# Carrying the edge stage's pairs of streams across the turn boundary, on one Trainium2 core

## The chip, the cores and the metric

The kernel runs on one core of one Trainium2 chip. The metric is device time in microseconds of one execution; three runs of the kernel before gave 1704.08, 1708.26 and 1710.77 us, median 1708.26. The engines are named as in the profile: PE (TensorE matmuls, PEld its weight loads), DVE (VectorE), ACT (ScalarE), POOL (GpSimd) and SP (SyncE). Each runs its own queue in order and they meet only through semaphores.

## The reference

The whole program is a graph attention over types of edges, an attention block, a state scan and a mixture of experts. The change touches the first of these alone, for 32 batch rows of 128 nodes with 128 channels, four iterations each:

```python
x_loc = ents                                   # x, (32, 128, 128)
x_ctx = broadcast(init_mem)
for t in range(4):
    xc = x_ctx * var_drop                      # mask
    pl, pc = lin(x_loc, w_pl), lin(xc, w_pc)
    x_joint = concat([x_loc, xc, pl * pc])
    q, k, v = lin(x_joint, w_q), lin(x_joint, w_k) * lin(cmd, w_pk), lin(x_joint, w_v) * lin(cmd, w_pv)
    for i in 1..4:                             # edge types, adj in 0..4
        s = (q @ w1[i])[:, :, None] + (k @ w2[i])[:, None, :]
        edge_score += where(adj == i, s, 0)
    e = where(edge_score > 0, edge_score, 0.2 * edge_score)
    prob = softmax(where(adj > 0, e, -9e15))
    message = prob @ v
    x_ctx = lin(concat([xc, message]), w_mu)
cond = lin(concat([x_loc, x_ctx]), w_cb)
```

`cond` (cond_tok in the kernel) is what the next stage reads.

## The kernel before

`edge_phase` (L71) works on streams. A stream is two batch rows, 256 columns; four streams (NS) are in work at a time, and TURNS = 4 turns do all 32 rows. Stream s has two PSUM banks of its own, X[s] and Y[s]. The streams form two pairs, EARLY (0, 1) and LATE (2, 3).

One iteration t of a pair is, in the order of its dependencies:

- PE `head`: pc = w_pc x xcT (L287). DVE `multiply`: mT = (pc + b) * plT (L453). PE: v and the edge columns ac, from xg, xcT and mT (L294, 12 products a stream). DVE `keep_ac` (L458), ACT `keep_v` (L354), then PE spreads the columns by eight transposes a stream (L303).
- ACT `lift` (L362) and DVE `late_types` (L468) take two edge types each, POOL `add_up` (L428, L432) masks and sums them with is_type. DVE `to_max` (L475 to L482), ACT `exp` (L369), DVE `to_prob` (L486, L488).
- PE `tail`: transposes of prob (L311), ACT `keep_probT` (L375), prob x v (L316), DVE msgT (L495), w_mu (L319, L322), DVE xcT (L502).

In the inner loop (`beside`, t = 1 to 3) the scores of one pair stand beside the tail and head of the other. The order is written out by hand for each engine, with counting semaphores between them; no planner is involved.

Around the inner loop each turn has a start and an end that are done for all four streams. Start: ACT copies x into xg (L394), the first context is written to xcT (L526), PE projects xg by w_pl (L327), DVE adds the bias (plT, L529) and marks the edge types (`mark_types`, L447, L448). End: LATE's last scores, both pairs' last `update`, ACT xctxT (L418), PE combine by w_cb (L340, L341), DVE cond_tok (L550). ACT waits for the last combine of a turn before it overwrites xg, and DVE's new xcT waits for a count that the last update gives.

Of the kernel before, what the change touches and what calls it, by code (L numbers as in the profile page):

```python
# [9 lines left out]
B, S, D = 32, 128, 128  # L10
# [60 lines left out]
def edge_phase(nc, a, K):  # L71
# [8 lines left out]
    NS = 4  # L80
# [6 lines left out]
    with ctx:  # L87
# [66 lines left out]
        with nc.Block() as block:  # L154
# [39 lines left out]
            def _(dve):  # L194
# [56 lines left out]
                dve.sem_inc(xc_ok, NS)  # L251
# [9 lines left out]
        def turn(i, s):  # L261

            return i * NS + (s + 1)

        def xc_count(i, s, t):

            return i * ((T_ITER + 1) * NS) + t * NS + (NS + s + 1)

        def types(i, s):

# [10 lines left out]
        with nc.Block() as block:  # L281
            @block.tensor
            def _(pe):
# [37 lines left out]
                        pe.wait_ge(msg_ok, round_(i, t, s))  # L321
                        pe.matmul(PS[:, X[s], ET:2 * ET], w_muT[:, 1, :], msgT[s][:, :], start=False, stop=True).then_inc(mu_raw, 1)  # L322

                with pe.Fori(0, TURNS) as i:
                    for s in range(NS):
                        pe.wait_ge(x_ok, turn(i, s))
                        pe.matmul(PS[:, X[s], 0:ET], w_plT[:, :], xg[s][:, :], start=True, stop=True).then_inc(pl_raw, 1)  # L327
                    head(i, 0, EARLY)
                    head(i, 0, LATE)
                    with pe.Fori(1, T_ITER) as t:  # L330
                        for pair in (EARLY, LATE):
                            tail(i, t - 1, pair)
                            head(i, t, pair)
                    for pair in (EARLY, LATE):
                        tail(i, T_ITER - 1, pair)
                    for s in range(NS):
# [5 lines left out]
                        mm.then_inc(combined_raw, 1)  # L342

            @block.scalar
            def _(act):
# [31 lines left out]
                def beside(i, t_scores, scores, t, other):  # L377

                    for s in scores[:1]:
                        lift(i, t_scores, s)  # L380
                    for s in other:
                        keep_probT(i, t - 1, s)
                    for s in scores[1:]:
                        lift(i, t_scores, s)
                    for s in other:
# [5 lines left out]
                with act.Fori(0, TURNS) as i:  # L391
                    for s in range(NS):

                        act.activation(xg[s][:, :], xT[:, bass.ds((i * NS + s) * ET, ET)], ACT.Copy).then_inc(x_ok, 1)  # L394
                    for s in range(NS):
                        set_columns(i, 0, s)
                    for s in EARLY:
                        keep_v(i, 0, s)
                    for s in EARLY:
                        lift(i, 0, s)  # L400
                    for s, o in zip(EARLY, LATE):
                        exp(i, 0, s)
                        keep_v(i, 0, o)
# [3 lines left out]
                    for s in LATE:  # L407
                        lift(i, T_ITER - 1, s)
                    for s in EARLY:
                        keep_probT(i, T_ITER - 1, s)  # L410
                    for s in LATE:
                        exp(i, T_ITER - 1, s)
                    for s in LATE:
                        keep_probT(i, T_ITER - 1, s)
                    for s in range(NS):

                        act.wait_ge(xc_ok, xc_count(i, s, T_ITER))
                        act.activation(xctxT[s][:, :], PS[:, X[s], ET:2 * ET], ACT.Identity, bias=b_mu).then_inc(xctx_ok, 1)  # L418
                    act.wait_ge(combined_raw, turn(i, NS - 1))

            @block.gpsimd
            def _(pool):
# [19 lines left out]
            def _(dve):  # L442
# [48 lines left out]
                def update(i, t, pair):  # L491
                    for s in pair:

                        dve.wait_ge(msg_raw, round_(i, t, s))
                        dve.scalar_tensor_tensor(out=msgT[s][:, :].rearrange("p (b j) -> p b j", b=EB),  # L495
                                                 in0=PS[:, Y[s], 0:ET].rearrange("p (b j) -> p b j", b=EB), scalar=b_v,
                                                 in1=pv[:, bass.ds(t, 1), bass.ds(i * (NS * EB) + s * EB, EB)]
                                                 .rearrange("p o b -> p (o b)").unsqueeze(2).to_broadcast([D, EB, S]),
                                                 op0=ALU.add, op1=ALU.mult).then_inc(msg_ok, 1)
                    for s in pair:  # L500
                        dve.wait_ge(mu_raw, round_(i, t, s))
                        dve.scalar_tensor_tensor(out=xcT[s][:, :], in0=PS[:, X[s], ET:2 * ET], scalar=b_mu,  # L502
                                                 in1=mask[:, bass.ds((i * NS + s) * ET, ET)], op0=ALU.add, op1=ALU.mult).then_inc(xc_ok, 1)

                def beside(i, t_scores, scores, t, other, first=False):

                    for s in scores:
                        late_types(i, t_scores, s)
                    if not first:
                        update(i, t - 1, other)  # L510
                    for s in other:
                        multiply(i, t, s)
                        if first:
                            mark_types(i, s)
                    for s in scores:
                        to_max(i, t_scores, s)
                    for s, o in zip(scores, other):
                        keep_ac(i, t, o)
                        to_prob(i, t_scores, s)

                with dve.Fori(0, TURNS) as i:
                    for s in range(NS):
                        g = i * NS + s

                        dve.wait_ge(xc_ok, xc_count(i, s, 0) - NS)
                        dve.tensor_scalar(xcT[s][:, :], mask[:, bass.ds(g * ET, ET)], init, None, ALU.mult).then_inc(xc_ok, 1)  # L526
                    for s in range(NS):
                        dve.wait_ge(pl_raw, turn(i, s))
                        dve.tensor_scalar(plT[s][:, :], PS[:, X[s], 0:ET], b_pl, None, ALU.add).then_inc(pl_ok, 1)  # L529
                    for s in EARLY:  # L530
                        multiply(i, 0, s)
                    for s in EARLY:
                        mark_types(i, s)
                    for s in EARLY:
                        keep_ac(i, 0, s)
                    beside(i, 0, EARLY, 0, LATE, first=True)
# [3 lines left out]
                    for s in LATE:  # L540
                        late_types(i, T_ITER - 1, s)
                    update(i, T_ITER - 1, EARLY)
                    for s in LATE:
                        to_max(i, T_ITER - 1, s)
                    for s in LATE:
                        to_prob(i, T_ITER - 1, s)
                    update(i, T_ITER - 1, LATE)
                    for s in range(NS):
                        dve.wait_ge(combined_raw, turn(i, s))
                        dve.tensor_tensor(cond_tok[:, bass.ds((i * NS + s) * EB, EB), :],  # L550
                                          PS[:, Y[s], 0:ET].rearrange("p (b d) -> p b d", b=EB),
                                          cb_rows[:, :].unsqueeze(1).to_broadcast([S, EB, D]), ALU.add).then_inc(group_done, 1)
                dve.wait_ge(group_done, TURNS * NS)
        signals.clear()

# [2056 lines left out]
```

## Time and profile before

| | |
|---|---|
| profiled execution, its own time | 1708.65 us |
| its span | 1706.9 us |
| median of three runs | 1708.26 us |
| PE busy | 1345.7 us (79%) |
| DVE busy | 1196.3 us (70%) |
| ACT busy | 757.4 us (44%) |
| POOL busy | 639.6 us (37%) |
| granted clock, mean | 0.908 |

Busy time is the sum of an engine's instructions in the span. It is an average over stages with different limits, so the stage that is changed is read by itself. The granted clock is the share of TensorE's full 2.4 GHz that the chip gave. In the timeline a row gives start, duration, engine, line and operands; the bracket at the end is the time the engine was idle before it and what ended that.

### The profile page before, as it was taken

How to read it: one execution, taken by the hardware profiler on the slowest of the kernel's cores; microseconds unless marked ns; L12 is line 12 of the kernel's file. 1: busy time of each engine (PE TensorE's matmuls, PEld its weight loads, DVE VectorE, ACT ScalarE, POOL GpSimd, SP SyncE). 2: the span in 40 equal slices, each digit the busy share in tenths (PEclk: the TensorE clock that was granted, in tenths of full speed). 3: DMA queues.
4: the chain of work that ended last, by engine and by line, in shares of the span. 5: the costliest groups of instructions: out<-in, count | busy, mean ns of one | idle time of the engine just before them, and what ended most of it. 6: DMA issues, size and time to landing. Idle time of an engine off the chain costs nothing. (4 is left out here: it accounts for less than half of the span.)

```text
span 1706.9 us, 32998 instructions
## 1 busy us (share of the span) xinstructions
PE 1345.7 (79%) x10056; PEld 968.6 (57%) x10056; DVE 1196.3 (70%) x3112; ACT 757.4 (44%) x2595; POOL 639.6 (37%) x873
## 2 busy tenths in 40 slices
PE   4786877877857889999985566659999996884995
PEld 3665656666635556666664444335555555763774
DVE  3787777868846678888873677658888884443554
ACT  1443443443417577778773233423333322331441
POOL 0442433424321112122211355645454522665663
PEclk9998999999979899999998677779999997897998
DMA  5000000000059992000000133441211103112334
GB/s 183 1 0 0 0 0 0 0 0 0 0 130 202 201 198 49 0 0 0 0 0 15 52 108 108 144 132 50 73 50 57 66 26 102 40 40 68 83 87 157
DMA packets 135914, 103.34 MB, mean 61 GB/s; under 512 B 26630, under 2 KB 126986, under 8 KB 133538
## 3 DMA queue, kind: packets, MB, share of 16 engines
q1 hardware_dynamic: 131298, 93.98, 22.6%
q0 software_dynamic: 4544, 8.47, 1.5%
q8 instruction: 37, 0.61, 0.1%
q14 instruction: 35, 0.29, 0.1%
HBM read 43.63 MB, written 59.70 MB: 61 GB/s over the span
## 5 line engine op out<-in xcount | busy, mean ns | idle before, releaser
L428 POOL TENSOR_TENSOR scored<-lifted,is_type 128x512 f32<-128x512 f32 x64 | 81.4, 1271 | 300.9 <-ACT lifted L362 300.9
L939 ACT ACTIVATE weight<-PS,head_nmax 128x128 f32<-128x128 f32 x512 | 144.8, 384 | 17.4 <-DVE head_nmax L1072 17.3
L1819 PE MATMUL PS<-x3T,diag 128*128 128x256 f32 x512 | 142.2, 401 | 0.6 <-DVE x3T L1940 0.5
L1877 ACT ACTIVATE diag<-ident,decay 128x128 f32<-128x128 f32 x256 | 86.3, 393 | 95.3 <-PE PS L1819 77.1
L369 ACT ACTIVATE prob<-logit,neg_max 128x128 f32<-128x128 f32 x128 | 50.0, 393 | 174.7 <-DVE neg_max L482 174.7
L1933 DVE SCALAR_TENSOR_TENSOR grown<-x3T,decay_now,PS 128x256 f32<-128x256 f32 x256 | 111.7, 477 | 17.8 <-PE PS L1808 3.4
L303 PE MATMUL PS<-ident,ac 128*128 128x128 f32 x512 | 72.6, 293 | 58.3 <-ACT v_tok L354 58.3
L1940 DVE TENSOR_SCALAR x3T<-PS 128x512 f32<-128x512 f32 x128 | 88.4, 691 | 17.7 <-PE PS L1819 11.7
L1072 DVE TENSOR_REDUCE head_nmax<-PS 128x4 f32<-128x512 f32 x128 | 85.3, 679 | 21.3 <-PE PS L800 21.3
L1819 PEld LDWEIGHTS PS<-x3T,diag 128*128 128x128 f32 x512 | 89.7, 195 | 17.7 <-ACT diag L1877 1.4
L303 PEld LDWEIGHTS PS<-ident,ac 128*128 128x128 f32 x512 | 60.5, 148 | 68.5 <-DVE ac L458 63.2
L2116 POOL DMA_INDIRECT y_d<-xnT x78 | 76.6, 982 | 53.1 <-issue 37.5
L1769 POOL TENSOR_TENSOR xnT<-xnT,y_new 128x128 f32 (+1 forms) x64 | 32.4, 529 | 150.3 <-ACT y_new L1890 150.3
L432 POOL TENSOR_TENSOR half<-scored 128x512 f32<-128x512 f32 x64 | 85.4, 1334 | 5.0
L2499 DVE COPY xnT<-PS 128x256 f32<-128x256 f32 x78 | 33.1, 425 | 72.5 <-PE PS L2238 72.5
L1749 POOL TENSOR_TENSOR bd_diag<-bd_all,same_batch 128x256 fp32r<-128x256 f32 x128 | 83.1, 682 | 0.0
L1833 PE MATMUL PS<-x3T,c_diag 128*32 128x256 f32 x1024 | 81.8, 391 | 0.4 <-DVE x3T L1943 0.4
L2096 POOL DMA_INDIRECT rows_d<-moe_rows,moe_index x64 | 63.5, 992 | 46.6 <-issue 46.6
L1808 PE MATMUL PS<-x_part,bd_diag 64*128 64x256 f32 x512 | 65.0, 332 | 19.3 <-POOL bd_diag L1749 19.3
L1808 PEld LDWEIGHTS PS<-x_part,bd_diag 64*128 64x128 f32 x512 | 38.5, 186 | 71.9 <-issue 71.3
L468 DVE SCALAR_TENSOR_TENSOR scored<-PS,ac,is_type 128x128 f32<-128x128 f32 x256 | 69.5, 343 | 11.0 <-PE PS L303 8.3
L362 ACT ACTIVATE lifted<-PS,ac 128x128 f32<-128x128 f32 x256 | 72.2, 376 | 10.5 <-PE PS L303 10.5
(343 smaller groups left out, 3727.8 us busy)
## 6 DMA issues: line engine op xcount, KB each, us to landing
rows_d<-no_row SPq DMA_DIRECT2D x7, 3640.0 KB, 43.1
x_part<-xn_d SPq DMA_DIRECT2D x16, 1024.0 KB, 4.6
xn_d<-xn_high SPq DMA_DIRECT2D x32, 256.0 KB, 2.7
xn_d<-xn_low SPq DMA_DIRECT2D x32, 256.0 KB, 2.9
xnT<-rows_d SPq DMA_DIRECT2D x78, 65.0 KB, 1.9
gateT<-y_d SPq DMA_DIRECT2D x16, 256.0 KB, 5.7
rows_d<-no_row SPq DMA_DIRECT2D x1, 3705.0 KB, 43.2
xT<-in_xT SPq DMA_DIRECT2D x1, 2048.0 KB, 8.8
```

The source lines that it names most:

```text
L303: mm = pe.transpose(PS[:, (X, Y)[m // 2][s], (b * 2 + m % 2) * S:(b * 2 + m % 2 + 1) * S], ac[s][:, b, TYPES + m:TYPES + m + 1].to_broadca ...
L428: pool.tensor_tensor(scored[s][:, :, 0:2, :], lifted[s][:, :, :, :], is_type[s][:, :, 0:2, :], ALU.mult)\
L432: pool.tensor_tensor(half[s][:, :, :, :], scored[s][:, :, 0:2, :], scored[s][:, :, 2:4, :], ALU.add).then_inc(half_ok, 1)
L939: ins = act.activation(weight[s][:, n, :], PS[:, 4 + 2 * s + r % 2, j * S:(j + 1) * S], ACT.Exp, bias=head_nmax[s][:, n:n + 1])
L1072: dve.tensor_reduce(head_nmax[s][:, 4 * quad(s, r):4 * quad(s, r) + 4], PS[:, 4 + 2 * s + r % 2, :].rearrange("p (j k) -> p j k", j=4), AX ...
L1749: pool.tensor_tensor(bd_diag[k][:, tt, :, :], bd_all[:, bass.ds(c * STEPS + (k * HALF + tt), 1), :].to_broadcast([128, 2 * BG, N_STATE]), ...
L1808: mm = pe.matmul(PS[:, bank(j, g), (g % 2) * DI:(g % 2 + 1) * DI], bd_diag[k][rows, tt, own_batches, :].rearrange("p b s -> p (b s)"), x_p ...
L1819: mm = pe.matmul(PS[:, bank(j, g), (g % 2) * DI:(g % 2 + 1) * DI], diag[:, j % DIAGS, g, :], state[(j - 1) % RING][:, g, :], start=False, ...
L1833: mm = pe.matmul(PS[g * WIDE:(g + 1) * WIDE, 4 + n % 2, 0:DI], c_diag[k][:, t, g, tt // QUART, :], state[j % RING][:, g, :], start=(t == 0 ...
L1877: ins = act.activation(diag[:, j % DIAGS, g, :], ident[:, :], ACT.Copy, scale=decay[:, g, bass.ds(c * STEPS + j, 1)])
L1933: ins = dve.scalar_tensor_tensor(out=grown[:, g - ON_PE, :], in0=state[(j - 1) % RING][:, g, :], scalar=decay_now[k][:, g, tt:tt + 1], in1 ...
L1940: dve.tensor_scalar(state[j % RING][:, 0:ON_PE, :], PS[:, bank(j, 0), :].rearrange("p (g c) -> p g c", g=ON_PE), CLIP, -CLIP, ALU.min, ALU ...
```

## The change

Between two turns the kernel no longer stops all four streams. A pair ends its last iteration of turn i, combines, and starts turn i + 1 while the other pair's scores are worked on. For this each engine's turn body is split: the first start stands ahead of the loop, the loop over turns runs TURNS - 1 times with the iterations and two `across` steps, and the last turn's iterations and end stand behind it. Separately, w_pl is applied to xT where it was loaded instead of to the copy xg. POOL's program is unchanged.

PE, what is taken out and what comes in:

```diff
-                with pe.Fori(0, TURNS) as i:
-                    for s in range(NS):
-                        pe.wait_ge(x_ok, turn(i, s))
-                        pe.matmul(PS[:, X[s], 0:ET], w_plT[:, :], xg[s][:, :], start=True, stop=True).then_inc(pl_raw, 1)
...
+                def start(i, pair):
+                    for s in pair:
+                        pe.matmul(PS[:, X[s], 0:ET], w_plT[:, :], xT[:, bass.ds((i * NS + s) * ET, ET)], start=True, stop=True).then_inc(pl_raw, 1)
+
...
+                for pair in (EARLY, LATE):
+                    start(0, pair)
+                for pair in (EARLY, LATE):
+                    for s in pair:
+                        pe.wait_ge(x_ok, turn(0, s))
+                        pe.wait_ge(pl_ok, turn(0, s))
+                    head(0, 0, pair)
+                with pe.Fori(0, TURNS - 1) as i:
+                    iterations(i)
+                    for pair in (EARLY, LATE):
+                        tail(i, T_ITER - 1, pair)
+                        combine(i, pair)
+                        start(i + 1, pair)
+                        for s in pair:
+                            pe.wait_ge(group_done, turn(i, s))
+                            pe.wait_ge(x_ok, turn(i + 1, s))
+                            pe.wait_ge(pl_ok, turn(i + 1, s))
+                        head(i + 1, 0, pair)
+                iterations(TURNS - 1)
+                for pair in (EARLY, LATE):
+                    tail(TURNS - 1, T_ITER - 1, pair)
+                    combine(TURNS - 1, pair)
```

ACT:

```diff
+                def context(i, s):
+                    act.wait_ge(mu_raw, round_(i, T_ITER - 1, s))
+                    act.activation(xctxT[s][:, :], PS[:, X[s], ET:2 * ET], ACT.Identity, bias=b_mu).then_inc(xctx_ok, 1)
+
+                def take_x(i, s):
+                    act.activation(xg[s][:, :], xT[:, bass.ds((i * NS + s) * ET, ET)], ACT.Copy).then_inc(x_ok, 1)
+
...
+                def across(i_scores, t_scores, scores, i, other):
+                    lifts(i_scores, t_scores, scores, i, T_ITER, other)
+                    for s in other:
+                        context(i, s)
+                    for s in other:
+                        set_columns(i + 1, 0, s)
+                    for s in other:
+                        act.wait_ge(combined_raw, turn(i, s))
+                        take_x(i + 1, s)
+                    for s, o in zip(scores, other):
+                        exp(i_scores, t_scores, s)
+                        keep_v(i + 1, 0, o)
+
...
+                with act.Fori(0, TURNS - 1) as i:
+                    iterations(i)
+                    across(i, T_ITER - 1, LATE, i, EARLY)
+                    across(i + 1, 0, EARLY, i, LATE)
+                iterations(TURNS - 1)
+                lifts(TURNS - 1, T_ITER - 1, LATE, TURNS - 1, T_ITER, EARLY)
+                for s in EARLY:
+                    context(TURNS - 1, s)
+                for s in LATE:
+                    exp(TURNS - 1, T_ITER - 1, s)
+                for s in LATE:
+                    keep_probT(TURNS - 1, T_ITER - 1, s)
+                for s in LATE:
+                    context(TURNS - 1, s)
```

DVE:

```diff
-                def beside(i, t_scores, scores, t, other, first=False):
-
+                def first_context(i, s):
+                    dve.tensor_scalar(xcT[s][:, :], mask[:, bass.ds((i * NS + s) * ET, ET)], init, None, ALU.mult).then_inc(xc_ok, 1)
+
+                def keep_pl(i, s):
+                    dve.wait_ge(pl_raw, turn(i, s))
+                    dve.tensor_scalar(plT[s][:, :], PS[:, X[s], 0:ET], b_pl, None, ALU.add).then_inc(pl_ok, 1)
+
+                def keep_cond(i, s):
+                    dve.wait_ge(combined_raw, turn(i, s))
+                    dve.tensor_tensor(cond_tok[:, bass.ds((i * NS + s) * EB, EB), :],
+                                      PS[:, Y[s], 0:ET].rearrange("p (b d) -> p b d", b=EB),
+                                      cb_rows[:, :].unsqueeze(1).to_broadcast([S, EB, D]), ALU.add).then_inc(group_done, 1)
+
...
+                def finish_scores(i_scores, t_scores, scores, i, t, other):
+                    for s in other:
+                        multiply(i, t, s)
+                    for s in scores:
+                        to_max(i_scores, t_scores, s)
+                    for s, o in zip(scores, other):
+                        keep_ac(i, t, o)
+                        to_prob(i_scores, t_scores, s)
+
...
+                def across(i_scores, t_scores, scores, i, other):
+                    for s in scores:
+                        late_types(i_scores, t_scores, s)
+                    messages(i, T_ITER - 1, other)
...
+                        dve.wait_ge(mu_raw, round_(i, T_ITER - 1, s))
+                        first_context(i + 1, s)
+                    for s in other:
+                        mark_types(i + 1, s)
+                    for s in other:
+                        keep_cond(i, s)
+                    for s in other:
+                        keep_pl(i + 1, s)
+                    finish_scores(i_scores, t_scores, scores, i + 1, 0, other)
...
+                for s in EARLY:
+                    late_types(0, 0, s)
+                for s in LATE:
+                    mark_types(0, s)
+                finish_scores(0, 0, EARLY, 0, 0, LATE)
+                with dve.Fori(0, TURNS - 1) as i:
+                    iterations(i)
+                    across(i, T_ITER - 1, LATE, i, EARLY)
+                    across(i + 1, 0, EARLY, i, LATE)
+                iterations(TURNS - 1)
+                for s in LATE:
+                    late_types(TURNS - 1, T_ITER - 1, s)
+                messages(TURNS - 1, T_ITER - 1, EARLY)
+                for s in LATE:
+                    to_max(TURNS - 1, T_ITER - 1, s)
+                for s in LATE:
+                    to_prob(TURNS - 1, T_ITER - 1, s)
+                for s in EARLY:
+                    keep_cond(TURNS - 1, s)
+                messages(TURNS - 1, T_ITER - 1, LATE)
+                for s in LATE:
+                    keep_cond(TURNS - 1, s)
```

The semaphore count of xc_ok loses the extra round that each turn's start used to add (`xc_count`, L265).

What that does to the queues. On DVE, the end of a turn before, stream 3 and then the cond_tok writes (four of them, one of which is shown); PS is PSUM, the number at a name is its stream:

```order
L495 SCALAR_TENSOR_TENSOR msgT3<-PS,bias,pv 128x256
L502 SCALAR_TENSOR_TENSOR xcT2<-PS,bias,mask 128x256 [waits edge_mu_raw0]
L502 SCALAR_TENSOR_TENSOR xcT3<-PS,bias,mask 128x256 [waits edge_mu_raw0]
L550 REGISTER_ALU [waits edge_combined_raw0]
L550 TENSOR_TENSOR cond_tok<-PS,cb_rows 128x256
```

and the same engine in the first `across` step of the change, for EARLY:

```order
L491 TENSOR_SCALAR is_type0<-adj 128x2x128 x4
L492 TENSOR_SCALAR no_edge0<-adj 128x256
L491 ISA
L491 TENSOR_SCALAR is_type1<-adj 128x2x128 x4
L492 TENSOR_SCALAR no_edge1<-adj 128x256
L558 ISA
L559 ISA [waits edge_combined_raw0]
L559 TENSOR_TENSOR cond_tok<-PS,cb_rows 128x256
L558 REGISTER_ALU
L559 ISA [waits edge_combined_raw0]
L559 TENSOR_TENSOR cond_tok<-PS,cb_rows 128x256
L555 TENSOR_SCALAR plT0<-PS,bias 128x256 [waits edge_pl_raw0]
```

Ahead of these rows stand msgT0, msgT1 and the first contexts xcT0 and xcT1, behind them plT1 and the two mT. So marks, cond_tok and plT moved from a place with all four streams to one between a pair's messages and its mT, with the other pair's `to_max` behind them. On PE, the start of a turn before, from the third of the four w_pl products:

```order
L327 MATMUL PS<-xg2,w_plT 128x256 [waits edge_x_ok0]
L326 REGISTER_ALU
L327 MATMUL PS<-xg3,w_plT 128x256 [waits edge_x_ok0]
L286 ISA
L287 MATMUL PS<-xcT0,w_pcT 128x256 [waits edge_xc_ok0]
L286 REGISTER_ALU
L287 MATMUL PS<-xcT1,w_pcT 128x256 [waits edge_xc_ok0]
```

and PE in the same `across` step, from the second stream's last combine products to pc:

```order
L329 MATMUL PS<-w_cbT,xctxT1 128x128
L328 MATMUL PS<-w_cbT,xg1 128x128
L329 MATMUL PS<-w_cbT,xctxT1 128x128
L334 ISA
L334 MATMUL PS<-xT,w_plT 128x256
L334 ISA
L334 MATMUL PS<-xT,w_plT 128x256
L357 REGISTER_ALU [waits edge_pl_ok0,edge_group_done0,edge_x_ok0]
L285 ISA [waits edge_pl_ok0,edge_x_ok0]
L286 MATMUL PS<-xcT0,w_pcT 128x256 [waits edge_xc_ok0]
L285 REGISTER_ALU
L286 MATMUL PS<-xcT1,w_pcT 128x256 [waits edge_xc_ok0]
```

The row of L357 holds the new waits. The products of w_pl read xT and follow the pair's combine directly; pc waits for plT of both streams.

## Rows read from the trace of the kernel before

**Rows 1.** busy time by windows: the last turn and one ordinary step, x is instructions
```profile
core 0: us, PE busy (x) PEld busy (x) DVE busy (x) ACT busy (x) POOL busy (x), PEclk, DMA share, GB/s
374.70:487.40 112.70, 86.89 (x552) 71.75 (x552) 87.40 (x257) 46.33 (x184) 41.36 (x32) 0.94 0.00 0
193.60:205.20 11.60, 9.75 (x64) 7.81 (x65) 9.46 (x29) 5.37 (x23) 5.04 (x4) 1.00 0.00 0
```

**Rows 2.** timeline, PE and DVE, one ordinary step
```profile
start us, us, engine line op out<-in xcount [idle before <-releaser]
193.60 2.09 PE L303 MATMUL PS<-ident,ac 128*128 128x128 f32 x16 [1.41 <-ACT v_tok L354]
...
198.12 0.48 DVE L495 SCALAR_TENSOR_TENSOR msgT<-PS,bias,pv 128x256 f32<-128x256 f32 x1 [0.32 <-PE PS L316]
198.87 1.01 DVE L502 SCALAR_TENSOR_TENSOR xcT<-PS,bias,mask 128x256 f32<-128x256 f32 x2 [0.27 <-PE PS L322]
200.15 1.01 DVE L453 SCALAR_TENSOR_TENSOR mT<-PS,bias,plT 128x256 f32<-128x256 f32 x2 [0.27 <-PE PS L287]
...
205.21 2.09 PE L303 MATMUL PS<-ident,ac 128*128 128x128 f32 x16 [1.41 <-ACT v_tok L354]
```

**Rows 3.** timeline, PE and DVE, one turn boundary
```profile
240.05 2.09 PE L303 MATMUL PS<-ident,ac 128*128 128x128 f32 x16 [1.41 <-ACT v_tok L354]
...
251.49 0.69 PE L311 MATMUL PS<-ident,prob 128*128 128x128 f32 x2 [4.86 <-DVE prob L488]
...
257.87 0.38 PE L340 MATMUL PS<-w_cbT,xg 128*128 128x128 f32 x2
...
261.73 0.42 DVE L550 TENSOR_TENSOR cond_tok<-PS,cb_rows 128x256 f32 x1 [0.47 <-PE PS L341]
...
281.59 3.54 PE L303 MATMUL PS<-ident,ac 128*128 128x128 f32 x16 [6.11 <-ACT v_tok L354]
...
294.66 0.51 PE L303 MATMUL PS<-ident,ac 128*128 128x128 f32 x3 [1.42 <-ACT v_tok L354]
```

**Rows 4.** timeline, ACT, DVE and PE, the start of a turn
```profile
262.05 1.34 ACT L394 ACTIVATE xg<-xT 128x256 f32 x4 [2.98 <-PE PS L341]
262.35 1.14 DVE L526 TENSOR_SCALAR xcT<-mask,bias 128x256 f32 x4 [0.20 <-issue]
262.51 1.99 PE L327 MATMUL PS<-xg,w_plT 128*128 128x256 f32 x8 [0.91 <-ACT xg L394]
263.41 1.65 DVE L529 TENSOR_SCALAR plT<-PS,bias 128x256 f32<-128x256 f32 x4
```

**Rows 5.** timeline, DVE, type marks of the late pair
```profile
159.51 0.89 DVE L447 TENSOR_SCALAR is_type<-adj 128x256 f32 x4
160.91 3.71 DVE L447 TENSOR_SCALAR is_type<-adj 128x256 f32 x4
```

**Rows 6.** timeline, POOL, the add-up in an ordinary step and beside the marks
```profile
199.84 1.27 POOL L432 TENSOR_TENSOR half<-scored 128x512 f32<-128x512 f32 x1
...
161.69 1.31 POOL L428 TENSOR_TENSOR scored<-lifted,is_type 128x512 f32<-128x512 f32 x1
163.08 1.39 POOL L432 TENSOR_TENSOR half<-scored 128x512 f32<-128x512 f32 x1
```

**Rows 7.** PE timeline behind two gaps, then the granted clock (PEclk) in windows
```profile
538.49 0.30 PE L826 MATMUL PS<-weightT,v_wide 128*32 128x128 f32 x2 [2.60 <-issue]
...
1425.16 0.45 PE L2137 MATMUL PS<-ident,moe_rows 128*128 128x128 f32 x1 [2.66 <-DVE moe_rows L2378]
...
538.49:545.00 6.51, 5.52 (x29) 2.56 (x28) 4.30 (x14) 5.03 (x24) 1.03 (x2) 1.00 1.25 197
1425.10:1431.00 5.90, 4.46 (x19) 3.69 (x19) 4.22 (x9) 1.19 (x2) 0.79 (x1) 0.50 1.12 265
251.40:258.20 6.80, 6.36 (x23) 5.35 (x24) 2.21 (x7) 2.07 (x8) 0.00 (x0) 0.54 0.00 0
933.50:947.00 13.50, 5.81 (x14) 4.67 (x15) 0.90 (x3) 2.14 (x4) 0.96 (x3) 0.50 0.24 46
```

More of the change, by code:

```diff
@@ L322, in tail, with combine @@
                         pe.matmul(PS[:, X[s], ET:2 * ET], w_muT[:, 1, :], msgT[s][:, :], start=False, stop=True).then_inc(mu_raw, 1)
-                with pe.Fori(0, TURNS) as i:
-                    for s in range(NS):
-                        pe.wait_ge(x_ok, turn(i, s))
-                        pe.matmul(PS[:, X[s], 0:ET], w_plT[:, :], xg[s][:, :], start=True, stop=True).then_inc(pl_raw, 1)
[L328 to L336, printed above, removed]
+                def combine(i, pair):
+                    for s in pair:
                         pe.wait_ge(xctx_ok, turn(i, s))
@@ L375, in keep_probT, with lifts @@
                     act.activation(probT[s][:, :, :], PS[:, X[s], 0:ET], ACT.Copy).then_inc(probT_ok, 1)
-                def beside(i, t_scores, scores, t, other):
+                def context(i, s):
[3 more added lines that the diff above has]
+                    act.activation(xg[s][:, :], xT[:, bass.ds((i * NS + s) * ET, ET)], ACT.Copy).then_inc(x_ok, 1)
+                def lifts(i, t_scores, scores, i_other, t, other):
                     for s in scores[:1]:
@@ L381, in beside @@
                     for s in other:
-                        keep_probT(i, t - 1, s)
+                        keep_probT(i_other, t - 1, s)
                     for s in scores[1:]:
                         lift(i, t_scores, s)
+                def beside(i, t_scores, scores, t, other):
+                    lifts(i, t_scores, scores, i, t, other)
                     for s in other:
@@ L389, in beside, with iterations @@
                         keep_v(i, t, o)
[L391 to L403, printed above, removed]
+                def across(i_scores, t_scores, scores, i, other):
[10 more added lines that the diff above has]
+                        keep_v(i + 1, 0, o)
+                def iterations(i):
                     with act.Fori(1, T_ITER) as t:
@@ L406, in _ @@
                         beside(i, t, EARLY, t, LATE)
[L407 to L419, printed above, removed]
+                for s in range(NS):
+                    take_x(0, s)
+                for s in range(NS):
+                    set_columns(0, 0, s)
+                for s in EARLY:
+                    keep_v(0, 0, s)
+                for s in EARLY:
+                    lift(0, 0, s)
+                for s, o in zip(EARLY, LATE):
+                    exp(0, 0, s)
+                    keep_v(0, 0, o)
+                with act.Fori(0, TURNS - 1) as i:
[12 more added lines that the diff above has]
+                    context(TURNS - 1, s)
             @block.gpsimd
@@ L507, in beside @@
+                def beside(i, t_scores, scores, t, other):
                     for s in scores:
                         late_types(i, t_scores, s)
-                    if not first:
-                        update(i, t - 1, other)
-                    for s in other:
[L512 to L536, printed above, removed]
+                    messages(i, t - 1, other)
@@ L539, in _ @@
                         beside(i, t, EARLY, t, LATE)
[L540 to L552, printed above, removed]
+                for s in range(NS):
+                    first_context(0, s)
+                for s in range(NS):
+                    keep_pl(0, s)
+                for s in EARLY:
+                    multiply(0, 0, s)
+                for s in EARLY:
+                    mark_types(0, s)
+                for s in EARLY:
+                    keep_ac(0, 0, s)
+                for s in EARLY:
+                    late_types(0, 0, s)
+                for s in LATE:
+                    mark_types(0, s)
+                finish_scores(0, 0, EARLY, 0, 0, LATE)
[11 more added lines that the diff above has]
+                    to_prob(TURNS - 1, T_ITER - 1, s)
+                for s in EARLY:
+                    keep_cond(TURNS - 1, s)
+                messages(TURNS - 1, T_ITER - 1, LATE)
+                for s in LATE:
+                    keep_cond(TURNS - 1, s)
                 dve.wait_ge(group_done, TURNS * NS)
```

15 lines of the change are left out of this document (12 added, 3 removed).

## The prediction

> **What bounds the kernel now.** I read the busy times by windows first [rows 1]. The edge stage ends at 487.4 us of the span; its last turn of four takes 112.7 us, and in it no engine is full: PE 87, DVE 87, ACT 46, POOL 41 us. So a chain that alternates between engines bounds it. The next stage starts behind a barrier, so what the chain saves comes off the span; the stages behind it have the same instructions before and after.
>
> Then one ordinary step of the inner loop, in which one pair's scores are worked on beside the other pair's projections [rows 2]. From one start of the ac transposes (L303) to the next is 11.60 us (193.60 to 205.20), of which DVE is busy 9.46 and PE 9.75 [rows 1]. I call T0 the end of the second msgT write, 198.12 + 0.48 = 198.60. The two mT writes end at 200.15 + 1.01 = 201.16, T0 + 2.56; what follows hangs on them.
>
> Then the turn boundary [rows 3]. The last ac transposes of a turn start at 240.05; those of the next turn's t = 1 start at 294.66, 54.6 us later. Three steps are advanced in it, which in the steady loop is 34.8 us. The reader is to see where the rest goes: up to 258 us only one pair has work (PE waits 4.86 us for prob), then 16 combine products follow from 257.87 to the last cond_tok write at 261.73, then xg is copied (262.05 [rows 4]), and then four w_pl products and four plT writes follow in a row. There are three such boundaries.
>
> **The change part by part.** A boundary becomes two crossings, in which one pair ends its turn and starts the next beside the other pair's scores, and then an ordinary step: 2A + 11.6 against 54.6. All hangs on A, the length of a crossing.
>
> A follows from DVE's new queue, counted from T0. In an ordinary step xcT is written at T0 + 0.27 and then mT. In a crossing there stand ahead of mT: two first-context writes, which wait for the same two mu products and take 0.26 each (four in 1.14 [rows 4]), done by T0 + 1.1; ten type marks, twice four in 0.89 and the no_edge writes in their tails, 2.0 us [rows 5]; two cond_tok writes of 0.42 and a little between, 0.9 [rows 3]; two plT writes of 1.65 / 4 = 0.41, 0.85 [rows 4]. That is T0 + 4.85 if nothing disturbs it.
>
> Something does. POOL's add-up ends at 199.84 + 1.27 = 201.11 [rows 6], T0 + 2.5. Four marks that were issued from 160.91 on took 3.71 us, against 0.89 for the four before them, while POOL worked from 161.69 to 164.47 with 0.08 between its two operations [rows 5, 6]. So a mark gets in only where a POOL operation ends. In a crossing one gets in at about T0 + 1.2 and nine wait until T0 + 2.5: they end at T0 + 4.4 instead of 3.1, and plT at T0 + 6.15. Bounds: nothing, and 2.8 us (3.71 - 0.89) if the collision is as large as the one seen. I take 1.3, since it is what the two time tables overlap by.
>
> Behind plT, PE does pc and DVE mT: in the ordinary step from the first xcT done (198.87 + 0.50) to the second mT done is 1.8 [rows 2]. So mT ends at T0 + 8.0, 5.4 later than in an ordinary step, and A = 11.6 + 5.4 = 17.0 (bounds 15.7 and 18.5). The cost cannot be below nothing: DVE gets 3.75 us of work ahead of mT that it did not have there.
>
> What the other engines get is under this. ACT writes xctxT as the mu products land; PE combines in 2 x 0.95 (257.87 to 261.73 for four streams [rows 3]) and projects xT in 2 x 0.5 (1.99 for four [rows 4]), done by T0 + 3.7; ACT's copy of xg (1.34 for four) is done by T0 + 3.3. The new wait of PE is for group_done, x_ok and pl_ok; behind it stand this pair's pc and v, and after them the other pair's prob transposes, whose scores DVE finishes behind mT in any case. Reading xT where it was loaded takes the ACT copy out of the way of w_pl, 0.91 us of PE idle at a boundary [rows 4]; in the new order plT waits for DVE, not for PE, so I give it nothing of its own. If DVE's queue were no cover, that 0.91 would be its worth.
>
> The clock. A crossing leaves PE without work from T0 + 3.7 to about T0 + 6.2, 2.5 us. Gaps of this size went both ways [rows 7]: after one of 2.60 us the granted clock was 1.00 (2.4 GHz), after one of 2.66 us 0.50 (1.2 GHz). After the gap of 6.11 us at the old boundary the 16 ac transposes took 3.54 us instead of 2.09 [rows 3, 2]. A slow stretch of this stage is about 6.8 us long (0.54 over 251.4 to 258.2 [rows 7]); the work in it grows by at most its half, 3.4 us, and 1.41 us of that falls in the wait that PE has ahead of its ac transposes anyway [rows 2]. So a crossing with it costs 2.0 more, one without nothing, and I take three of the six: A is 18.0 on average.
>
> Each boundary saves 54.6 - 36.0 - 11.6 = 7.0 us, three save 21.0. At the end of the last turn the early pair's combine and cond_tok move forward, so half of the 16 products (3.86 us with their writes [rows 3]) leave the tail, 1.9 us, and the late pair's xctxT no longer waits for an xcT that nobody reads, 0.1: 2.0 saved. At the beginning the late pair's ten marks stand ahead of both its mT, so its v starts later; I charge 1.0 (bounds -1 and 3). Sum: 21.0 + 2.0 - 1.0 = 22.0. The profiled execution took 1708.65 us (span 1706.9, 1.75 around it), 0.4 above the median of the runs; 1708.65 - 22 = 1687.
>
> On the collision the Trainium skill has a rule (SBUF — State Buffer, "Who interferes with whom"): a VectorE operation in a 2-port mode and a GpSimd operation shut each other out, and the one that issues second "fully blocks" until the first has finished. The trace agrees for the marks. By that rule the first-context writes, fp32 with one tensor in SBUF, would be shut out too, the marks would end 0.4 us later in each of six crossings, and the sum would give 1689.
>
> **The rivals.** (B) The marks slip past POOL and the clock stays up. A = 15.7, each boundary saves 54.6 - 31.4 - 11.6 = 11.6, in all 34.8 + 1.0: 1673. For it: only 1.3 us of POOL's work meets them. Against: the 3.71 us. (C) Every crossing loses the clock. A = 19.0, each saves 5.0, in all 15 + 1: 1693. For it: one of the two gaps, and the new gaps are six. (D) The overlap is mostly nominal: the change puts DVE's work in one queue, the collision is as large as the one seen and the clock is lost. A = 18.5 + 2.0, each saves 2.0, in all 6 + 1: 1702. For it: DVE is 82% busy in an ordinary step before it gets the rest. (E) Slower: the half clock lasts through the whole crossing, as it lasted 13.5 us elsewhere [rows 7]. PE has 9.75 + 1.9 + 1.0 = 12.65 us of work in it, 25.3 at half, and becomes the bound: 2 x 25.3 + 11.6 = 62.2, 7.6 lost three times, less 1.0: 1730. It decides from A = (54.6 - 11.6) / 2 = 21.5 on. Against: the slow stretches of this stage ended within 7 us.
>
> **How the numbers follow.** Forecast 0.55, B 0.20, C 0.12, D 0.08, E 0.05. Half a per cent (8.5 us) is about what a measurement of this kernel can tell, so faster means under 1699.7: the forecast, B and most of C, 0.84; same is D and the tail of C, 0.11; slower is E, 0.05. The range is 1672 to 1702, from B to D, and leaves out E and the tails of B and D.
>
> **What would show it.** Right: three boundaries of about 47.6 us instead of 54.6, the stage ending near 466 instead of 487.4; in each crossing PE idle 2 to 3 us ahead of pc, ended by plT; marks of one pair over more than 2 us where POOL works. Crossings of 16 us say B, half clock after every gap says C. It would be wrong if the wait ahead of pc were ended by xg, combine or xctxT, if the other pair's maximum waited for half, or if the ordinary step were no longer 11.60.

## The result, and the profile after

The changed kernel takes 1667.28 us (median of four runs, 1665.47 to 1672.36) against 1708.74 us. The medians divide to 0.976; the ratio on record is 0.978, 95% interval 0.9762 to 0.9797, which is 37.6 us of 1708.74. The forecast was 1687, range 1672 to 1702: the direction was right, the time fell outside the range, and by the medians 41.5 us were gained instead of 22. The profiled execution took 1665.47 us, its span is 1663.7.

The page of the profile of the kernel after, busy times of the engines:

```profile
span 1663.7 us, 32964 instructions
...
PE 1331.2 (80%) x10056; PEld 952.4 (57%) x10056; DVE 1189.5 (71%) x3096; ACT 758.3 (46%) x2595; POOL 635.4 (38%) x873
```

Hardly any work went away (PE 14.5 us less, DVE 6.8). The time came out of waiting, so I cut it by place, with the start of the ac transposes as the mark in the edge stage and the start of the heads' matmuls (the products of weightT with sum_cols and v_wide) as the mark of a pass in the attention stage.

**In the edge stage 25.1 us.** The last cond_tok write ends at 462.33 us instead of 487.46. Of this the three boundaries give 24.5 (before 54.73, 54.62 and 54.56 from mark to mark, after 45.92, 46.86 and 46.67), the beginning 0.9 and the end of the last turn 2.6; 15 further ordinary steps of turns 0 to 2 take 11.80 or 11.81 instead of 11.61 or 11.62 and give 2.85 back.

The timeline of the kernel after, one crossing (the first of the second boundary). T0, the end of the second msgT write, is 236.78 + 0.48 = 237.26:

```profile
236.78 0.48 DVE L538 SCALAR_TENSOR_TENSOR msgT<-PS,bias,pv 128x256 f32<-128x256 f32 x1 [0.39 <-PE PS L315]
...
237.14 1.27 POOL L472 TENSOR_TENSOR scored<-lifted,is_type 128x512 f32<-128x512 f32 x1
...
237.67 2.24 DVE L551 TENSOR_SCALAR xcT<-mask,bias 128x256 f32 x2 [0.40 <-PE PS L321]
...
238.48 1.27 POOL L476 TENSOR_TENSOR half<-scored 128x512 f32<-128x512 f32 x1
...
239.83 0.89 DVE L491 TENSOR_SCALAR is_type<-adj 128x256 f32 x4
...
240.84 0.89 DVE L491 TENSOR_SCALAR is_type<-adj 128x256 f32 x4
...
241.84 0.74 DVE L559 TENSOR_TENSOR cond_tok<-PS,cb_rows 128x256 f32 x2
242.51 0.86 DVE L555 TENSOR_SCALAR plT<-PS,bias 128x256 f32<-128x256 f32 x2
...
243.62 2.07 PE L286 MATMUL PS<-xcT,w_pcT 128*128 128x256 f32 x4 [2.65 <-DVE plT L555]
244.87 0.48 DVE L497 SCALAR_TENSOR_TENSOR mT<-PS,bias,plT 128x256 f32<-128x256 f32 x1 [1.50 <-PE PS L286]
```

These rows show DVE's queue: contexts, marks, cond_tok, plT, one behind the other without a wait of note, and PE idle for 2.65 us until plT. plT ends at 243.37, T0 + 6.11; the forecast had 6.15. In this crossing pc then ran at half clock (2.07 us for both streams) and DVE waited 1.50 us for it. In the next crossing it did not, as these rows of the same timeline show:

```profile
261.61 1.13 PE L286 MATMUL PS<-xcT,w_pcT 128*128 128x256 f32 x4 [2.63 <-DVE plT L555]
262.34 0.91 DVE L497 SCALAR_TENSOR_TENSOR mT<-PS,bias,plT 128x256 f32<-128x256 f32 x2 [0.97 <-PE PS L286]
```

Two gaps of 2.65 and 2.63 us, one followed by half clock and one not; [rows 7] had shown the same of 2.60 and 2.66. Crossings took 17.05 to 17.07 us at full clock (four) and 18.00 and 18.01 with the loss (two).

**In the attention stage 17 us, which I had not looked for.** Busy time by windows of the kernel before, about a pass each (us, then busy time and instructions of each engine, the granted clock, the DMA share and GB/s):

```profile
core 0: us, PE busy (x) PEld busy (x) DVE busy (x) ACT busy (x) POOL busy (x), PEclk, DMA share, GB/s
520.80:548.70 27.90, 21.48 (x241) 14.77 (x240) 20.04 (x52) 18.39 (x69) 4.67 (x7) 1.00 1.24 203
548.70:577.00 28.30, 23.89 (x245) 16.58 (x244) 19.21 (x54) 18.04 (x66) 4.75 (x10) 0.88 1.21 201
577.00:606.00 29.00, 24.17 (x257) 17.28 (x256) 20.51 (x56) 19.32 (x71) 5.77 (x11) 0.94 1.20 203
606.00:635.00 29.00, 24.05 (x247) 16.74 (x247) 19.54 (x55) 18.30 (x67) 4.77 (x10) 0.88 1.12 198
635.00:659.00 24.00, 21.90 (x252) 15.88 (x250) 19.93 (x55) 18.71 (x70) 5.28 (x10) 1.00 0.77 124
```

And of the kernel after, the same passes:

```profile
521.00:545.00 24.00, 21.90 (x251) 15.88 (x251) 19.92 (x54) 18.71 (x69) 5.29 (x10) 1.00 1.23 209
545.00:569.00 24.00, 21.89 (x250) 15.89 (x250) 19.88 (x54) 18.70 (x69) 5.27 (x10) 1.00 1.12 190
569.00:593.00 24.00, 21.90 (x251) 15.95 (x250) 19.85 (x55) 18.70 (x69) 5.28 (x10) 1.00 1.11 203
593.00:617.00 24.00, 21.89 (x251) 15.95 (x250) 19.94 (x55) 18.70 (x70) 5.27 (x10) 1.00 1.18 199
```

A pass takes about 28 to 29 us before and 24.0 after, beside the same transfers (the fill of rows_d, about 200 GB/s in both). From mark to mark the four passes take 113.63 us before and 96.38 after, 17.25 less. The whole span is 43.2 us shorter: 25.1 at the end of the edge stage, 24.1 at the first mark of the attention stage (1.0 lost between), 17.25 here, and 1.8 behind these passes. The 1.0 goes with the clock: from the end of the edge stage to the first mark the work is the same, but the granted clock is lower after the change and PE busy longer. Before:

```profile
487.46:532.20 44.74, 24.25 (x117) 13.84 (x117) 20.44 (x60) 17.93 (x68) 8.00 (x23) 0.73 1.09 217
```

and after:

```profile
462.33:508.08 45.75, 24.96 (x116) 14.16 (x117) 20.44 (x59) 17.93 (x68) 8.00 (x23) 0.70 1.11 216
```

Behind the passes PE is busy 862.4 us instead of 864.3 for the same 6701 matmul records. That matches the 1.8; no run was made on its cause.

What the slow passes have is in PE's timeline of the kernel before, the end of one heads run:

```profile
532.20 1.08 PE L821 MATMUL PS<-weightT,sum_cols 128*32 128x128 f32 x32
533.10 1.06 PE L826 MATMUL PS<-weightT,v_wide 128*32 128x128 f32 x32
533.97 1.06 PE L821 MATMUL PS<-weightT,sum_cols 128*32 128x128 f32 x32
534.84 1.04 PE L826 MATMUL PS<-weightT,v_wide 128*32 128x128 f32 x29
538.49 0.41 PE L826 MATMUL PS<-weightT,v_wide 128*32 128x128 f32 x3 [2.60 <-issue]
```

PE stops with three of 128 matmul records left and waits for nothing that the profile shows. By group over 500 to 640 us of the kernel before (busy us, mean ns | idle before and what ended it):

```profile
L826 PE MATMUL PS<-weightT,v_wide 128*32 128x128 f32 x256 | 10.5, 281 | 14.4 <-issue 14.4
```

and over 475 to 640 us of the kernel after, the same passes and one more:

```profile
L904 PE MATMUL PS<-weightT,v_wide 128*32 128x128 f32 x384 | 12.7, 273 | 0.0
```

### The profile page after: what moved, and what is told of

The parts are those of the page before. It is cut to its first block and busy times, and to the rows that moved or that the text cites. A ratio compares the mean times of both kernels' runs of the same rounds, so it can differ in the third digit from the quotient of the medians.

```text
span 1663.7 us, 32964 instructions
## 1 busy us (share of the span) xinstructions
PE 1331.2 (80%) x10056; PEld 952.4 (57%) x10056; DVE 1189.5 (71%) x3096; ACT 758.3 (46%) x2595; POOL 635.4 (38%) x873
## 5 line engine op out<-in xcount | busy, mean ns | idle before, releaser
L302 PE MATMUL PS<-ident,ac 128*128 128x128 f32 x512 | 66.7, 275 | 42.6 <-ACT v_tok L375 42.6
L302 PEld LDWEIGHTS PS<-ident,ac 128*128 128x128 f32 x512 | 54.2, 136 | 53.6 <-DVE ac L502 47.8
L476 POOL TENSOR_TENSOR half<-scored 128x512 f32<-128x512 f32 x64 | 81.4, 1272 | 5.0
```

What stands on the lines that cost most here:

```text
L302: mm = pe.transpose(PS[:, (X, Y)[m // 2][s], (b * 2 + m % 2) * S:(b * 2 + m % 2 + 1) * S], ac[s][:, b, TYPES + m:TYPES + m + 1].to_broadca ...
L476: pool.tensor_tensor(half[s][:, :, :, :], scored[s][:, :, 0:2, :], scored[s][:, :, 2:4, :], ALU.add).then_inc(half_ok, 1)
```

## The experiments

**What starves PE in the attention stage.** Two things were to be told apart: where TensorE's code stands, or when the stage meets the fill.
```profile
q8 instruction: 39, 0.64, 0.2%
```

0.64 MB in 39 packets is 16.4 kB a packet. The Trainium skill (Advanced Engine Details and Errata, "ISA Cache") gives a cache line of 16 KB, which is 256 instructions; the packet size agrees. So I shifted code and nothing else.

Run e1, before with 117 instructions more, ahead of the edge stage:

```diff
                 pe.matmul(PS[:, 0, 0:B], w_qinT[:, :], ...).then_inc(q_lin_raw, 1)
+                for _ in range(234):      # two waits become one instruction
+                    pe.wait_ge(small_in, 16 * len(loads))
                 pe.wait_ge(q_ok, 1)
```

> The kernel before, with 117 instructions more in TensorE's program (waits on a semaphore that has long been reached, put where TensorE waits for VectorE's chain at the start), and nothing else: everything behind them stands 117 instructions later in TensorE's program, which is where the changed kernel has it, counted in blocks of 256 instructions. Theory 1 (where TensorE's code for the first passes of the attention stage falls in the blocks that are fetched decides whether it runs dry while the big fill is under way): the four stalls of 2.9 to 4.4 us at the end of the heads' matmuls are gone, the passes between 521 and 635 us take 24.0 instead of 27.9 to 29.0, and the time is about 16 us under before, 1692 to 1693, with the edge stage as in before (boundaries 54.6). Theory 2 (the stalls hang on when the stage begins against the fill, not on where the code stands): all four stalls stay, 1708, as in before. Theory 3 (other parts of the change, on another engine, took them away): the same, 1708.

Measured: 1699.4 us against 1704.76 of before on the same chip, ratio 0.9965 (0.9951 to 0.998). The expected 1692 to 1693 was missed. The pad itself was dearer than I had allowed: PE's waits for the edge stage's set-up show 12.0 us where the kernel before has 4.9, which is 7.1 more, and the first ac transposes start 5.8 us later; so 6 to 7 us are the pad's. Another 2.9 us go between the end of the edge stage and the first mark of the attention stage (47.66 us instead of 44.74), where the granted clock was 0.68 instead of 0.73; e11 lost the same there (47.64). Passes from mark to mark were 24.17, 24.06, 24.07, 24.06, no stall, and by group:

```profile
L828 PE MATMUL PS<-weightT,v_wide 128*32 128x128 f32 x293 | 9.9, 273 | 0.0
```

Run e2, the changed kernel with 139 more in the same way:

> The changed kernel with 139 such waits more in TensorE's program at the same place: its attention code then stands as far into a block of 256 as in before. Theory 1: the four stalls come back, passes of 28 to 29 us instead of 24.0, and the time is about 16 us above the changed kernel's, 1683. Theories 2 and 3: no stall, 1667 to 1668, the pad costing under 1 us at the start.

Measured: 1687.87 us, 20.6 above the changed kernel (1683 was expected), of which the pad is 8.0 to 9.5 (the first mark comes 8.0 later, the wait is 14.4 against 4.9). The stalls are back, passes of 28.57, 27.93, 25.11 and 29.49:

```profile
517.77 1.05 PE L906 MATMUL PS<-weightT,v_wide 128*32 128x128 f32 x30
...
522.55 0.41 PE L906 MATMUL PS<-weightT,v_wide 128*32 128x128 f32 x2 [3.73 <-issue]
```

Run e3, the control with 256 more:

> The control: the kernel before with 256 such waits more in TensorE's program, one whole block, so that the code stands as far into a block as in before. Theory 1: the stalls stay as they are, 1708 to 1712 (the pad costs 0 to 4 us at the start, where TensorE may not hide all of it). A theory by which any added instruction would do: no stall, 1692.

Measured: 1727.81 us, in two runs. The pad's 256 waits cost 22.3 (27.2 against 4.9), which leaves 1705.5, the time of before; stalls of 2.91, 3.48, 0.82 and 4.16 us stand in the same four passes. So a whole block changes nothing and 117 changes all.

Run e4, before, with the fill issued late:

```diff
+                sp.wait_ge(k_ok[0], 8)
                 places = K["rows_d"].rearrange("(n p) c -> p n c", p=S)
```

> The kernel before, with the fill of the routed rows (the big transfer of the attention stage) issued only when unit 8 of the attention stage has its keys, so that the first passes, whose code is fetched, run without it. Theory 1 (block boundary and fill together): the stalls go, passes of 24.0, 1692 to 1693, and nothing later is late, as the rows are needed only by the expert stage. If the fetch alone does it, whatever the transfers do: the stalls stay, 1708. If the fill itself slows TensorE (not the fetch), a stall of like size moves to the passes beside the fill's new place: 1700 to 1708.

Measured: 1694.35 us, ratio 0.9943 (0.9924 to 0.9962). Passes of 24.16, 24.05, 24.07 and 24.05, and none slower where the fill now runs, although it moves nearly as much there (168 GB/s; about 200 in the first passes of the kernel before):

```profile
650.00:800.00 150.00, 137.40 (x1627) 99.72 (x1629) 123.10 (x336) 115.64 (x419) 33.76 (x65) 1.00 0.98 168
```

So the fill by itself does not slow PE. What it does in the first passes can be read from the packets of the instruction queue, below.

Run e9, the changed kernel with both the shift of 139 and the late fill:

> The changed kernel with the 139 waits that brought the stalls back (code placed as in before), and the fill issued only at unit 8, as in the run of before without stalls. Theory 1 (the stalls need both, the placement and the fill): no stall, passes of 24.0; against the changed kernel only the pad's 9.5 us at the start stay, 1677, some 11 under the same kernel with its fill early. If the placement alone were enough in this kernel: stalls as with the fill early, 1688.

Measured: 1674.97 us, 12.9 under e2, no stall. Both conditions are needed, in either kernel.

Run e11, before with 64 instructions more:

> The kernel before with 64 waits more instead of 117 (a quarter of a block; the pad costs about 1.3 us at the start). It tells how wide the harmless placement is. If any placement but that of before is harmless: no stall, about 1708 + 1 - 16 = 1693. If the stall shrinks as the boundary moves through the dense run: stalls of about half the size, 1698 to 1702. If a quarter of a block changes nothing: 1708 to 1710.

Measured: 1693.52 us, ratio 0.992 (0.989 to 0.9951), the pad 1.4 of it. All passes 24.05 to 24.17; in the four runs of 128 records one gap of 0.2 us put to "issue" is left.

My second guess, a stall that shrinks by half, was wrong: a quarter of a block is enough. The traces say why. By my count all twelve stalls of before, e2 and e3 stand within a few instructions of one place, 198 to 200 beyond a multiple of 256, with 2 to 7 of the 128 records of the run left. The run begins 4 to 14 instructions behind such a place. So a run of 256 instructions fills one block almost exactly and is through it in 3.5 us.

The 16 KB packets of the instruction queue carry the block that is missing. In before, one is in the 0.2 us from 535.7, none in the 3.7 us ahead of it; the stall of 2.60 us begins at 535.89 (before, 535.7 to 535.9):

```profile
q8 instruction: 1, 0.02, 40.8%
```

In e4, where no fill runs, the one of the same run, which there starts at 532.26, comes at 531.8 (e4, 531.7 to 531.9):

```profile
q8 instruction: 1, 0.02, 28.7%
```

The same holds for all of them. From one such packet of before to that of the next pass are 512 recorded TensorE instructions, two blocks. With the fill under way the packet starts 2.1 to 5.9 us after the start of the run (before, e2 and e3), takes 1.0 to 1.3 us, and PE goes on 1.2 to 1.7 us after its end, in each of the twelve stalls. Without the fill (e4 and e9) it starts between 0.7 us ahead of the start of the run and 0.9 us behind it, early enough for a run of 3.5 us. So each stall is a block of code that came late, and the fill is what delays the packet. With 64 more instructions a block holds some 60 of the slower ones ahead of the run, and the packet starts 0.2 to 5.0 us ahead of the run in e11, beside the same fill. When the fetch is asked for, in a kernel whose fill is early, is only inferred from e4 and e9.

**What sets the edge stage.** Run e5, the marks behind plT in `across`:

```diff
                     for s in other:
-                        mark_types(i + 1, s)
-                    for s in other:
                         keep_cond(i, s)
                     for s in other:
                         keep_pl(i + 1, s)
+                    for s in other:
+                        mark_types(i + 1, s)
```

> The changed kernel with VectorE's crossing in another order: the first contexts, then cond_tok and plT, and the ten type marks only behind them, ahead of the multiplication that waits for pc. My reading (VectorE's queue sets the crossing, and the marks stand ahead of what TensorE waits for): plT is ready about 2 us sooner, pc runs beside the marks, and the 1.5 us that VectorE waited for pc at half clock in the crossing read (0.8 or so at full clock) are gone: a crossing of 15.6 to 16.2 instead of 17.05 to 18.00, six of them, 6 to 9 us off: 1658 to 1662. Rival (cond_tok and plT then wait for TensorE's combination and pl, which the marks now cover): what is gained at pc is lost ahead of it, crossings stay at 17, 1667.

Measured: 1658.89 us, ratio 0.9714 (0.9698 to 0.9731), 8.4 us under the changed kernel's median, which was taken on another chip; there the kernel before took 1.65 us more. In the profiled runs the six crossings together are 7.6 us shorter and the stage ends 7.05 us sooner. Crossings 16.10 us, all six, the clock never lost in one. DVE's timeline of it:

```profile
236.55 2.24 DVE L551 TENSOR_SCALAR xcT<-mask,bias 128x256 f32 x2 [0.40 <-PE PS L321]
238.71 0.86 DVE L559 TENSOR_TENSOR cond_tok<-PS,cb_rows 128x256 f32 x2
239.48 0.89 DVE L555 TENSOR_SCALAR plT<-PS,bias 128x256 f32<-128x256 f32 x2
240.29 0.89 DVE L491 TENSOR_SCALAR is_type<-adj 128x256 f32 x4
...
242.30 0.88 DVE L497 SCALAR_TENSOR_TENSOR mT<-PS,bias,plT 128x256 f32<-128x256 f32 x2
```

and PE's wait ahead of pc:

```profile
240.62 1.12 PE L286 MATMUL PS<-xcT,w_pcT 128*128 128x256 f32 x4 [0.77 <-DVE plT L555]
```

No wait is left on DVE from xcT to mT: its queue is the crossing. PE's gap is 0.77 instead of 2.65 us.

Run e6, DVE's loop over the first three turns written out:

```diff
-                with dve.Fori(0, TURNS - 1) as i:
+                for i in range(TURNS - 1):
```

> The changed kernel with VectorE's loop over the first three turns written out (TensorE, ScalarE and GpSimd keep theirs, so TensorE's code stands where it stood). Theory: the 0.19 us by which an ordinary step is longer in turns 0 to 2 (11.80 against 11.61 in the last turn, which stands outside the loop) is VectorE's register work on the values of its waits inside the nested loop: the steps fall to 11.61, some 20 of them, 3 to 4 us off: 1663 to 1664. Rival (it comes from another engine's loop, or from what the crossing does to the order between the pairs): steps stay at 11.80, 1667.

Measured: 1664.0 us, ratio 0.9752 (0.9734 to 0.977). Steps 11.60 to 11.62 in all turns, and the stage ends 3.5 us sooner, although the six crossings together are 0.7 us longer. So the 0.19 us come from how DVE's loop over the turns is written. They are not the price of a loop inside a loop as such: the kernel before has the same two loops on DVE and steps of 11.61. What in the new, longer loop body costs them was not tested. A step of the kernel after, DVE:

```profile
200.56 0.48 DVE L538 SCALAR_TENSOR_TENSOR msgT<-PS,bias,pv 128x256 f32<-128x256 f32 x1 [0.35 <-PE PS L315]
...
202.24 1.08 DVE L547 SCALAR_TENSOR_TENSOR xcT<-PS,bias,mask 128x256 f32<-128x256 f32 x2 [0.32 <-PE PS L321]
203.52 1.08 DVE L497 SCALAR_TENSOR_TENSOR mT<-PS,bias,plT 128x256 f32<-128x256 f32 x2 [0.20 <-PE PS L286]
```

The xcT and mT pairs take 1.08 us where [rows 2] has 1.01, and e6 has 1.01 again: the second write of a pair starts later, behind instructions that are not counted as busy.

Run e7, pl projected from xg again:

> The changed kernel with one part of the change undone: pl is projected from xg, the copy of x that ScalarE makes, and waits for it. Theory (VectorE's queue has the marks to do until well after pl is there, so pl's operand does not matter in a crossing): crossings of 17.05 as before, at most 1 us more at the start of the stage: 1667 to 1669. Rival (the early pl is worth what ScalarE's copy takes in each crossing, 0.4 to 0.9 us six times): 1670 to 1673.

Measured: 1667.75 us against 1667.28, no difference; crossings 17.06 and 18.01 as in the changed kernel. The stage ends 1.5 us later, lost at the start of the stage: the first ac transposes start 1.2 us later (43.78 against 42.55), the next come another 0.2 later. That is no proof of a cost there, as the first start lies between 41.55 and 43.10 in the other kernels that have the same beginning (the changed one, e5, e6, e8, e10). So reading x where it is loaded gives nothing in a crossing.

Run e8, e5 and e6 together:

> The changed kernel with both: the marks behind plT, and VectorE's loop over the turns written out. If the two act on different places (crossings and ordinary steps), their gains add: about 10 to 12 us under the changed kernel, 1655 to 1658. If they are one and the same slack, no more than the better of the two alone.

Measured: 1656.87 us (1656.71 to 1658.11), ratio to before 0.9707 (0.9691 to 0.9723). Crossings 16.0 to 16.3, steps 11.61; the stage ends at 450.28, 12.0 sooner than in the changed kernel, and 10.4 of it reach the time. This version beats both kernels. Run e10, the same with the late fill:

> The fastest kernel so far (marks behind, VectorE's turns written out) with the late fill. Its passes have no stall already, so by theory 1 nothing is gained: 1656 to 1657. If the fill also slows other parts of the first passes (ScalarE, VectorE, their own code), some us would come off: 1650 to 1655. If the fill placed later meets something else, it is slower.

Measured: 1656.38 us. Nothing is gained where no stall is.

## Why the prediction was wrong

The step that failed is the sentence in its first part: "what the chain saves comes off the span; the stages behind it have the same instructions before and after". They have the same instructions, but at other places in the program, and the time of straight-line code beside a heavy transfer depended on the place. The four stalls stood in the trace of before; one of them is even quoted in [rows 7], as an example of a clock gap. I read the clock behind it and did not ask what "issue" was waiting for. It was worth 17 us in the profiled execution; over the runs of the experiments 10 to 13 (e4 against before 10.4; e1 and e11 11 to 13 with the pad taken off; e9 against e2 12.9). The stalls vary in size from 0.8 to 5 us. With the 25.1 of the edge stage that makes 35 to 38, which agrees with the 37.6 of the ratio better than with the 41.5 of the medians. No rival held it either, and so the range ended at 1672, above the median by 5.

The steps for the edge stage, one by one:

- The crossing. Forecast 17.0 without a clock loss; measured 17.05. plT at T0 + 6.15; measured 6.11, and that is in part luck. The two parts inside it were the other way round: the marks ran unhindered (twice 0.89), and the first contexts, for which I had taken 0.26 each, were the ones shut out, 2.24 us for two while POOL worked from 237.14 to 239.75. The rule that I had cited for this (the Trainium skill, SBUF — State Buffer, "Who interferes with whom") is what the trace shows. It did not add the 0.4 us that I gave it, because the marks then came behind POOL's work.
- The clock. Forecast three losses of 2.0; measured two of 0.95. A was 17.37 on average instead of 18.0. The price was too high: the slow stretch had been taken as 6.8 us long, and pc's 2.07 us instead of 1.13 are the whole of the 0.95.
- The boundaries. Forecast 47.6 us; measured 45.92, 46.86 and 46.67, together 24.5 saved instead of 21.0.
- The ordinary step. Forecast 11.60, unchanged; measured 11.80 in turns 0 to 2, 2.85 us lost in all. I had named this as something that would prove me wrong. e6 shows that it lies in DVE's new loop over the turns, and not what in it.
- Beginning and end. Forecast a loss of 1.0 and a gain of 2.0; measured gains of 0.9 and 2.6. The charge of 1.0 for the late pair's marks was of the wrong sign in the sum; no run takes the beginning apart.
- x read where it is loaded. Forecast nothing in a crossing; e7 shows nothing there. Whether it is part of the gain at the beginning is not shown.

The sum for the stage was 22.0 and came to 25.1, with errors of both signs in it. Had only that reached the span, the time would have been about 1683.5, inside the range.

## What to carry to other kernels

An idle time that the profile puts to "issue", in code that runs once, beside a heavy transfer, was here a supply of instructions that came too late. It can appear or go with any edit ahead of it; look for such gaps in the stages that the change does not touch, and give them a price, before the forecast. They are removed by moving the transfer to where a loop's code is already at hand (e4), which cost nothing here, or by a shift of the dense run against the blocks. In a crossing of pipelines, put what another engine waits for first in the queue and fill the wait with what nobody waits for: that gave 7 to 8 us here.

## What the hardware showed that I had not expected

- A run of 256 TensorE instructions was through in 3.5 us, and the block behind it came 0.8 to 5.0 us too late while a fill of 200 GB/s was under way, PE going on 1.2 to 1.7 us after the end of its 16 KB packet; without the fill, in e4 and e9, there was no stall. The same code 64 instructions further on ran without a stall.
- An instruction of PE that only waits on semaphores long reached cost about 0.1 us (256 of them 27.2 us).
- Two gaps of PE of 2.65 and 2.63 us, in the same place of the program, were followed by half and by full clock; with 0.77 us the clock was lost in none of six crossings in e5 and in two of six in e8, where a crossing then took 16.3 instead of 16.1 from mark to mark.
- The same iterations took 11.80 us a step with DVE's turns in one counted loop that also holds the crossings, and 11.61 with the turns written out (e6); in the kernel before, with a shorter loop body, a counted loop over the turns took 11.61 too.
